# A graph and expert layer on one core: the scan over the nodes with six row buffers, its sums and the first edge steps in another order

## The chip, the cores and the metric

The kernel runs on one core of a Trainium2 chip. The core has five engines with queues of their own: TensorE (PE; PEld is its loading of weights), VectorE (DVE), ScalarE (ACT), GpSimd (POOL) and SyncE (SP), which here only starts transfers. Sixteen DMA engines move the data. The metric is device time of one execution in microseconds, the median of several. Before the change three runs gave 1457.95, 1454.62 and 1458.56 us, median 1457.95.

## The reference, cut to what matters

10,000 rows `x` of 512 numbers, 10,000 edges (`src`, `dst`, sorted by `dst`). The first layer works on the rows after a layer norm, `h`:

```python
xn  = batchnorm(h)                        # mean and variance of each column over all 10,000 rows
agg = segment_sum(xn[src], dst) / max(deg, 1)
conv_out = relu(agg @ W_conv + b_conv)
# attention with random features over the first 64 rows of h only (Wq, Wk, Wv, proj, Wo)
x = x + batchnorm(conv_out + h_attn + h)
# then a second layer norm and 8 experts with top-2 gate, F = 64, plus a shared expert
```

The batch norm's scale is multiplied into `W_conv`, so no edge can be convolved before the sums over all 10,000 rows are known. The change touches only the part up to that point.

## The kernel before

The program has three blocks one after the other: `scan_and_edges`, `combine_nodes` and `experts`. Only the first is changed. Each engine runs its own list of instructions in the order in which the code is written; semaphores tie the lists together. There is no scheduler.

**The scan.** The rows come in 20 "quads" J = 0 to 19 of 512 rows (the last has 272). For each quad:

- SP starts the load (`load_quad`, L289) into one of three slots of `node_x`, once PE and ACT are done with the quad three earlier (L286, L287). Behind it in the same queue goes a write of 1 MB of zeros to `gsum` (`zero`, L296), the table into which the edges will be summed.
- DVE takes mean and variance of each row (`node_statistics`, L541 to L547). POOL raises the variance to the power -1/2 (`node_rstd`, L370). DVE makes the shift (`node_shift`, L553). `node_affine` holds both, scale and shift of each row.
- PE adds up the scaled rows (`add_x`, L810), waiting for `rstd_ready` alone.
- ACT squares the normalised rows (`square`, L443) into four buffers `h_square`, one for each tile of the quad. POOL adds the squares up (`add_squares`, L378), except tile 0 of the even quads and the whole last quad, which PE adds (L818). ACT may write tile k again when the engine that sums tile k of the quad before is done. So tile 0 of an odd quad J waits for PE's sum of J - 1, which stands behind `add_x(J)` in PE's list.

POOL's list is: `node_rstd(J)`, then `add_squares(J-1)`. DVE's is: `node_statistics(J)`, then what quad J has of the attention (L690 to L749), then `node_shift(J)`.

**The attention** of the first 64 rows goes through the same lists, a piece with each quad: projections (L824), scores (L830), the largest score of a head (`peaks`, L579), exponentials on ACT (L450), features on DVE (L595), a reduction over partitions on POOL for quad 10 (L401), the products of keys and values (L887), and the output projection (L910).

**The edges** are taken in 40 steps of 256. POOL gathers their rows from `x` (`gather`, L384, two indirect transfers for each step) into a ring of six buffers `edge_x`; from quad 12 on one gather stands in each quad. DVE takes their statistics, POOL the power (L393), ACT normalises them and rounds them to a high part (`edge_h_and_high`, L462 and L468), DVE takes the low part (`edge_low`, L671). PE sums the rows with equal destination (`sum_by_destination`, L937, 16 matmuls) and multiplies by the weights (`convolve`, L951, 24 matmuls). POOL adds the result to `gsum` (L421).

**Between scan and edges.** ACT copies the two rows of sums out of PSUM (L504). PE turns them into columns and adds the partition sums of the shifts and squares with 16 small matmuls (L920 to L923). DVE makes the variance (L759 to L763), POOL its power (L411), DVE the scale (L767), ACT and DVE the scaled weights (L511, L771). `convolve(0)` comes behind `sum_by_destination(1)`, and that behind the wait for the weights.

## Time and profile before

| | |
|---|---|
| median of three runs | 1457.95 us (1454.62 to 1458.56) |
| the profiled execution: its own time, its span | 1452.97 us, 1451.2 us |
| start to the first convolution (scan, attention, sums) | 0 to 207.16 us |
| 40 edge steps | 207.16 to about 532 us |
| `combine_nodes` and `experts` | about 532 to 1451.2 us |
| PE busy, DVE, ACT, POOL, of the span | 88%, 63%, 44%, 42% |

The span is the profiler's own; 1.8 us of the execution lie around it. All figures below are of this one execution. Its time is lower than each of the three runs. PE is busy at 88% of the span, but much less before 207 us, where no engine is full and each waits for others in turn.

### The profile page before, as it was taken

How to read it: one execution, taken by the hardware profiler on the slowest of the kernel's cores; microseconds unless marked ns; L12 is line 12 of the kernel's file. 1: busy time of each engine (PE TensorE's matmuls, PEld its weight loads, DVE VectorE, ACT ScalarE, POOL GpSimd, SP SyncE). 2: the span in 40 equal slices, each digit the busy share in tenths (PEclk: the TensorE clock that was granted, in tenths of full speed). 3: DMA queues.
4: the chain of work that ended last, by engine and by line, in shares of the span. 5: the costliest groups of instructions: out<-in, count | busy, mean ns of one | idle time of the engine just before them, and what ended most of it. 6: DMA issues, size and time to landing. Idle time of an engine off the chain costs nothing. (4 is left out here: it accounts for less than half of the span.)

```text
span 1451.2 us, 16839 instructions
## 1 busy us (share of the span) xinstructions
PE 1278.7 (88%) x5443; PEld 861.4 (59%) x5443; DVE 915.3 (63%) x2347; ACT 633.4 (44%) x1032; POOL 616.0 (42%) x493
## 2 busy tenths in 40 slices
PE   5857689999999975999992699999999998999998
PEld 1213168777787751222221588888878887888886
DVE  6555757776676725565643767776666767766652
ACT  2434356555555623565650444334434433344431
POOL 5647827776676631000002344544444444444321
PEclk9987979999999986999995799999999999999999
DMA  9985908888778768999854113322223322322111
GB/s 330 330 262 175 317 13 142 151 142 146 138 138 139 124 71 287 348 325 308 304 210 161 71 59 116 114 91 87 88 88 108 112 99 95 107 87 81 45 59 45
DMA packets 118941, 221.73 MB, mean 153 GB/s; under 512 B 14432, under 2 KB 19580, under 8 KB 118862
## 3 DMA queue, kind: packets, MB, share of 16 engines
q1 hardware_dynamic: 100942, 178.69, 37.1%
q0 software_dynamic: 17920, 42.12, 16.7%
q8 instruction: 34, 0.56, 0.2%
q14 instruction: 45, 0.37, 0.1%
HBM read 137.05 MB, written 83.72 MB: 152 GB/s over the span
## 5 line engine op out<-in xcount | busy, mean ns | idle before, releaser
L1548 POOL TENSOR_TENSOR hid_low<-work,hid_high 128x512 fp32r<-128x512 f32 (+1 forms) x80 | 107.0, 1337 | 233.0 <-ACT hid_high L1587 233.0
L421 POOL DMA_INDIRECT gsum<-arena,scatter_at x80 | 128.9, 1612 | 104.3 <-DMA gsum<-arena,scatter_at 61.3
L1819 PE MATMUL bank<-y_high,w_in_high 128*128 128x512 f32 (+1 forms) x400 | 162.4, 406 | 1.4 <-DVE y_low L1682 1.4
L1856 PE MATMUL bank<-w_out_high,hid_high 128*128 128x512 f32 (+1 forms) x395 | 159.2, 403 | 0.7 <-issue 0.7
L1819 PE MATMUL bank<-y_high,w_in_low 128*128 128x512 f32 (+1 forms) x400 | 156.9, 392 | 0.0
L1819 PE MATMUL bank<-y_low,w_in_high 128*128 128x512 f32 (+1 forms) x400 | 156.8, 392 | 0.0
L1856 PE MATMUL bank<-w_out_high,hid_low 128*128 128x512 f32 (+1 forms) x395 | 156.0, 395 | 0.0
L1856 PE MATMUL bank<-w_out_low,hid_high 128*128 128x512 f32 (+1 forms) x395 | 155.6, 394 | 0.0
L810 PE MATMUL bank<-node_x,node_affine 128*1 128x512 f32 (+1 forms) x158 | 86.3, 697 | 54.4 <-POOL node_affine L370 54.4
L951 PE MATMUL bank<-w_low,sum_high 128*128 128x512 f32 x320 | 125.9, 393 | 0.0
L951 PE MATMUL bank<-w_high,sum_low 128*128 128x512 f32 x320 | 125.8, 393 | 0.0
L951 PE MATMUL bank<-w_high,sum_high 128*128 128x512 f32 x320 | 125.7, 393 | 0.0
L1523 POOL TENSOR_TENSOR z_in<-z_in,bn_rows 128x512 f32<-128x512 f32 (+1 forms) x79 | 115.4, 1491 | 7.8 <-DMA z_in<-zbuf 5.7
L443 ACT ACTIVATE h_square<-node_x,node_affine 128x512 f32<-128x512 f32 (+1 forms) x79 | 58.4, 804 | 121.5 <-PE bank L818 84.1
L1693 DVE TENSOR_TENSOR rows<-rows,bank 128x512 f32<-128x512 f32 (+1 forms) x79 | 53.8, 681 | 87.6 <-PE bank L1856 87.6
L937 PE MATMUL bank<-same,h_high 128*128 128x256 f32 x320 | 86.1, 303 | 22.4 <-DVE h_low L671 19.9
L1582 ACT ACTIVATE work<-bank,b_hidden 128x512 f32<-128x512 f32 (+1 forms) x80 | 54.1, 679 | 115.9 <-PE bank L1819 115.0
L1249 DVE SCALAR_TENSOR_TENSOR z_rows<-sum_in,h 128x512 f32<-128x512 f32 (+1 forms) x79 | 54.3, 687 | 66.0 <-ACT h L1166 65.9
L1648 DVE TENSOR_TENSOR rows<-rows,bn_rows 128x512 f32<-128x512 f32 (+1 forms) x79 | 95.2, 1205 | 0.0
L1155 POOL TENSOR_TENSOR rstd<-rstd,neg_half 128x4 f32<-128x4 f32 x1 | 1.0, 1042 | 214.7 <-DVE rstd L1303 214.7
L384 POOL DMA_INDIRECT edge_x<-in_x,src_col x80 | 80.9, 1012 | 23.5 <-issue 23.5
L378 POOL TENSOR_TENSOR h_sum<-h_sum,h_square 128x512 f32<-128x512 f32 x66 | 84.5, 1281 | 11.8 <-ACT h_square L443 4.7
(255 smaller groups left out, 2822.7 us busy)
## 6 DMA issues: line engine op xcount, KB each, us to landing
gsum<-zeros SPq DMA_DIRECT2D x20, 1032.0 KB, 11.0
sum_in<-gsum SPq DMA_DIRECT2D x19, 1032.0 KB, 8.3
node_x<-in_x SPq DMA_DIRECT2D x19, 1024.0 KB, 7.2
x_in<-in_x SPq DMA_DIRECT2D x19, 1024.0 KB, 10.3
zbuf<-z_rows SPq DMA_DIRECT2D x19, 1024.0 KB, 5.1
z_in<-zbuf SPq DMA_DIRECT2D x19, 1024.0 KB, 5.2
rows<-in_x SPq DMA_DIRECT2D x19, 1024.0 KB, 5.3
out<-rows SPq DMA_DIRECT2D x19, 1024.0 KB, 4.3
```

Of the source, the lines that this page charges most:

```text
L378: nc.gpsimd.tensor_tensor(h2_sum[:], h2_sum[:], h_square[:, k, :], ALU.add).then_inc(pool_squares, 1)
L384: nc.gpsimd.indirect_dma_start(edge_x[:, j % RING, b, :], None, x[:, :], bass.IndirectOffsetOnAxis(ap=src_col[:, 2 * j + b:2 * j + b + 1], ...
L421: nc.gpsimd.indirect_dma_start(gsum[:, :], bass.IndirectOffsetOnAxis(ap=scatter_at[:, j % 4, b:b + 1], axis=0), rows_out[:, j % 4, b, :], ...
L443: nc.scalar.activation(h_square[0:n, k, :], node_x[0:n, J % 3, k, :], ACT.Square, bias=node_affine[0:n, a, 1:2], scale=node_affine[0:n, a, ...
L810: last = nc.tensor.matmul(x_bank[0:1, :], node_affine[0:n, a, 0:1], node_x[0:n, J % 3, k, :], start=(a == 0), stop=(a == z.FULL), skip_gro ...
L937: last = nc.tensor.matmul(bank[2 * s + half][:, c % 2 * EDGES:(c % 2 + 1) * EDGES], part[:, s, a, c * P:(c + 1) * P], same[:, j % 3, a, :] ...
L951: last = nc.tensor.matmul(bank[4 + 2 * s + b][:], m[:, s, k, at], w[:, k, :], start=(k == 0 and m is sum_high and w is w_high), stop=(k == ...
L1523: nc.gpsimd.tensor_tensor(z_in[0:n, s, tile, :], z_in[0:n, s, tile, :], bn2_rows[0:n, 0, :], ALU.mult).then_inc(scaled, 1)
L1548: nc.gpsimd.tensor_tensor(hid_low[:, s, c, 0:width], product[:, c % 2, 0:width], hid_high[:, s, c, 0:width], ALU.subtract).then_inc(hid_lo ...
L1648: nc.vector.tensor_tensor(rows[0:n, r, tile, :], rows[0:n, r, tile, :], bn2_rows[0:n, 1, :], ALU.add).then_inc(x1_ready, 1)
L1819: last = nc.tensor.matmul(psum[:, 0:width], w[:, k, c * P:(c + 1) * P], m[:, s, k, 0:width], start=(k == 0 and m is y_high and w is w_in_h ...
L1856: last = nc.tensor.matmul(out_bank[tile % 2][0:n, :], m[:, s, k, at], w[:, k, :], start=(k == order[0] and m is hid_high and w is w_out_high),
```

## The change

In the scan:

- `node_x` and `edge_x` share one tensor, `ring`, of six slots of a quad. Quads 0 to 14 use slot J mod 6; quads 15 to 19 use slots 0, 1 and 2. Slots 3, 4 and 5 are the ring of gathered edges from quad 13 on. A quad up to 14 waits for the quad six earlier, one from 15 on for the quad three earlier.
- SP starts six loads ahead. The load stands ahead of the zeros of its iteration; quads 9 to 11 have zeros alone.
- Gathers start with quad 13 instead of 12, edge statistics with 15 instead of 14.
- Tile 0 of the even quads is squared into two buffers of its own, for PE, tile 0 of the odd ones into another, for POOL. No odd quad waits for PE any more.
- On DVE `node_shift(J-1)` stands right behind `node_statistics(J)`, ahead of the attention's piece of quad J. The shift of a quad is now behind the statistics of the next.
- On ACT `edge_h_and_high(0)` and `(1)` stand between the squares of quads 18 and 19.

Between scan and edges:

- The sum of squares that POOL holds is added by one matmul into the same PSUM row as PE's, ahead of the squares of quad 19. The 16 small matmuls become eight transposes and one matmul, and stand behind `sum_by_destination(0)`.
- `sum_by_destination(1)` stands ahead of the wait for the weights; `convolve(0)` is next behind it.
- On ACT `sums_high(0)` is ahead of the scaled weights; on DVE both `edge_low` and `scatter_index(0)` are ahead of the wait for the sums, `scatter_index(1)` and `edge_shifts(1)` behind the variance.

The diff, cut to its core:

```diff
+    LONG = 15
+    EARLIER = [J - 6 if J < LONG else J - 3 for J in range(QUADS)]
+    slot = [J % 6 if J < LONG else EARLIER[J] % 6 % 3 for J in range(QUADS)]
+    FIRST_GATHER = 13
+    def square_slot(J, k):
+        return k if k > 0 else (5 if J % 2 else J % 4 * 2)
...
         def load_quad(J):
-            s = J % 3
-            if J > 2:
-                sp.wait_ge(x_summed, J - 2)
-                sp.wait_ge(h_squared, tiles_until(J - 2))
+            s = slot[J]
+            if EARLIER[J] >= 0:
+                sp.wait_ge(x_summed, EARLIER[J] + 1)
+                sp.wait_ge(h_squared, tiles_until(EARLIER[J] + 1))
...
         for J in range(QUADS):
+            if 6 <= J + 6 < LONG:
+                load_quad(J + 6)
+            elif LONG <= J + 3 < QUADS:
+                load_quad(J + 3)
             zero(4 * J, 4)
-            if J + 3 < QUADS:
-                load_quad(J + 3)
...
     (POOL)
-            if J == 12:
-                pool.wait_ge(idx_ready, 1)
-            if 12 <= J < 12 + RING:
-                gather(J - 12)
+            if J == FIRST_GATHER:
+                pool.wait_ge(idx_ready, 2)
+                pool.wait_ge(x_summed, 12)
+                pool.wait_ge(h_squared, tiles_until(12))
+            if FIRST_GATHER <= J < FIRST_GATHER + RING:
+                gather(J - FIRST_GATHER)
...
     (ACT)
         for J in range(QUADS):
             square(J)
+            if J == QUADS - 2:
+                act.wait_ge(attention_over, 1)
+                edge_h_and_high(0)
+                edge_h_and_high(1)
...
         last.then_inc(sum_rows_ready, 1)
-        act.wait_ge(attention_over, 1)
-        edge_h_and_high(0)
-        edge_h_and_high(1)
+        sums_high(0)
         act.wait_ge(bn1_ready, 1)
...
     (DVE)
             node_statistics(J)
+            if J > 0:
+                node_shift(J - 1)
...
             if J == 18:
                 edge_shifts(0)
                 same_destination(0)
-                scatter_index(0)
-            node_shift(J)
-
+                edge_statistics(3)
+        node_shift(QUADS - 1)
...
     (PE)
+        pe.wait_ge(pool_squares, pool_squares_until(QUADS) + 1)
+        nc.tensor.matmul(square_bank[0:1, :], ones[:, 0:1], h2_sum[:], start=False, stop=False, skip_group_check=True
+                         ).then_inc(pe_squares, 1)
         add_squares(QUADS - 1)
...
         pe.wait_ge(attention_over, 1)
         sum_by_destination(0)
+        pe.wait_ge(shift_summed, 1)
+        pe.wait_ge(sum_rows_ready, 1)
+        for k in range(2):
+            for c in range(DC):
+                nc.tensor.transpose(bank[5][:, k * DC + c:k * DC + c + 1], sum_rows[:, k, c * P:(c + 1) * P],
+                                    ident[0:1, 0:1])
+        nc.tensor.matmul(bank[5][:, 2 * DC:2 * DC + 1], ones[:], shift_sum[:], start=True, stop=True
+                         ).then_inc(sums_ready, 1)
+        sum_by_destination(1)
         pe.wait_ge(w_low_ready, DC)
-        for j in range(STEPS):
+        convolve(0)
+        for j in range(1, STEPS):
```

DVE's list at quads 8 to 10, before: `q_peak` and `q_bias` close the attention's piece of quad 8, `arena` (TENSOR_SCALAR) is the features of quad 9, and each `node_affine` is the shift of one quad.

```order
L579 TENSOR_REDUCE q_peak<-bank 64x2 x4
L589 SCALAR_TENSOR_TENSOR q_bias<-q_norm,q_peak 64x8
L553 SCALAR_TENSOR_TENSOR node_affine<-node_mv,node_affine 128x4
L541 BN_STATS node_stats<-node_x 128x6 x4
L544 BN_AGGR node_mv<-node_stats 128x2 x4
L547 TENSOR_SCALAR node_var<-node_mv 128x4
L595 TENSOR_SCALAR arena<-arena 64x2048
L553 SCALAR_TENSOR_TENSOR node_affine<-node_mv,node_affine 128x4
L541 BN_STATS node_stats<-node_x 128x6 x4
```

The same place after:

```order
L604 TENSOR_REDUCE q_peak<-bank 64x2 x4
L614 SCALAR_TENSOR_TENSOR q_bias<-q_norm,q_peak 64x8
L566 BN_STATS node_stats<-ring 128x6 x4
L569 BN_AGGR node_mv<-node_stats 128x2 x4
L572 TENSOR_SCALAR node_var<-node_mv 128x4
L578 SCALAR_TENSOR_TENSOR node_affine<-node_mv,node_affine 128x4
L620 TENSOR_SCALAR arena<-arena 64x2048
L566 BN_STATS node_stats<-ring 128x6 x4
```

Between `q_bias` and the shift of quad 8 the statistics of quad 9 now stand; the features of quad 9 keep their place, and the shift of quad 9 has gone behind the statistics of quad 10.

PE's list from the last quad on, before (`node_affine`: the sums of `x`; `h_square`: squares; `same`: the sum by destination, of whose 16 matmuls the first stands here):

```order
L810 MATMUL bank<-node_x,node_affine 1x512 x7
L818 MATMUL bank<-h_square,ones 1x512 x4
L920 MATMUL bank<-ones,sum_rows 128x1
L921 MATMUL bank<-shift_sum,ones 128x1
L922 MATMUL bank<-ones,h_sum 128x1
L923 MATMUL bank<-ones,sum_rows 128x1
...
L937 MATMUL bank<-same,h_high 128x256
```

The same place after:

```order
L836 MATMUL bank<-ring,node_affine 1x512 x7
L844 MATMUL bank<-h_square,ones 1x512
L940 MATMUL bank<-h_sum,ones 1x512
L844 MATMUL bank<-h_square,ones 1x512 x3
L954 MATMUL bank<-same,h_high 128x256
...
L979 MATMUL bank<-ident,sum_rows 128x1 x8
L981 MATMUL bank<-shift_sum,ones 128x1
L954 MATMUL bank<-same,h_high 128x256
```

The small matmuls were four times the group of four; now nine instructions stand between the two sums by destination, and the matmul over `h_sum` has gone ahead of the last squares.

ACT's list from quad 12 on, before (`arena<-edge_x` and `h_high`: edge steps 0 and 1):

```order
L443 ACTIVATE h_square<-node_x,node_affine 128x512 x30
L443 ACTIVATE h_square<-node_x,node_affine 16x512
L504 ACTIVATE sum_rows<-bank 1x512 x2
L462 ACTIVATE arena<-edge_x,edge_shift,edge_rstd 128x512 x2
L468 ACTIVATE h_high<-arena 128x512 x2
L462 ACTIVATE arena<-edge_x,edge_shift,edge_rstd 128x512 x2
L468 ACTIVATE h_high<-arena 128x512 x2
L511 ACTIVATE w_high<-arena,bn 128x512 x4
L476 ACTIVATE sum_high<-bank 128x512 x4
```

The same place after:

```order
L467 ACTIVATE h_square<-ring,node_affine 128x512 x28
L486 ACTIVATE arena<-ring,edge_shift,edge_rstd 128x512 x2
L492 ACTIVATE h_high<-arena 128x512 x2
L486 ACTIVATE arena<-ring,edge_shift,edge_rstd 128x512 x2
L492 ACTIVATE h_high<-arena 128x512 x2
L467 ACTIVATE h_square<-ring,node_affine 128x512 x2
L467 ACTIVATE h_square<-ring,node_affine 16x512
L532 ACTIVATE sum_rows<-bank 1x512 x2
L500 ACTIVATE sum_high<-bank 128x512 x2
L537 ACTIVATE w_high<-arena,bn 128x512 x4
L500 ACTIVATE sum_high<-bank 128x512 x2
```

The eight instructions of edge steps 0 and 1 went ahead of the last three squares; two of the four `sum_high` went ahead of the scaled weights.

## Rows read from the trace of the kernel before

**Rows 1.** Stretches: start:end, length, busy us of PE, PEld, DVE, ACT, POOL, clock, DMA.
```profile
95.80:109.00 13.20, 0.03 (x1) 0.00 (x0) 2.88 (x10) 1.56 (x3) 0.49 (x2) 0.64 0.79 257
...
126.70:180.60 53.90, 38.75 (x117) 11.57 (x116) 36.69 (x105) 17.14 (x24) 43.56 (x38) 0.87 0.95 296
...
207.10:532.00 324.90, 304.96 (x1577) 256.59 (x1576) 218.95 (x660) 187.85 (x309) 211.30 (x163) 0.98 0.75 131
```

**Rows 2.** Waits: engine, line, releaser, total us, times, longest us.
```profile
SPq L287 <- ACT h_square L443: 117.0, 15, 20.7
...
ACT h_square L443 <- PE bank L818: 84.1, 10, 18.7
```

**Rows 3.** Timeline of PE, scan: start, length, engine, line, operation, count, idle before.
```profile
31.71 5.02 PE L810 MATMUL bank<-node_x,node_affine 128*1 128x512 f32 x8 [3.00 <-POOL node_affine L370]
...
74.23 3.59 PE L810 MATMUL bank<-node_x,node_affine 128*1 128x512 f32 x8
```

**Rows 4.** Timeline of DVE, the quads with attention.
```profile
77.20 2.46 DVE L541 BATCH_NORM_STATS2 node_stats<-node_x 128x6 f32<-128x512 f32 x4
...
83.14 1.94 DVE L595 TENSOR_SCALAR arena<-arena 64x2048 f32<-64x2048 f32 x1 [2.87 <-ACT arena L450]
...
85.01 1.22 DVE L553 SCALAR_TENSOR_TENSOR node_affine<-node_mv,node_affine 128x4 f32<-128x4 f32 x1
...
89.06 0.17 DVE L547 TENSOR_SCALAR node_var<-node_mv 128x4 f32<-128x4 f32 x1
...
121.93 1.61 DVE L595 TENSOR_SCALAR arena<-arena 64x2048 f32<-64x2048 f32 x1 [7.70 <-ACT arena L450]
```

**Rows 5.** Timeline of ACT, squares of quad 11.
```profile
116.09 2.93 ACT L443 ACTIVATE h_square<-node_x,node_affine 128x512 f32<-128x512 f32 x4 [18.73 <-PE bank L818]
```

**Rows 6.** Timeline of POOL, from the sums of quad 9 to the gathers.
```profile
90.30 5.50 POOL L378 TENSOR_TENSOR h_sum<-h_sum,h_square 128x512 f32<-128x512 f32 x4
...
101.55 0.39 POOL L401 PARTITION_ALL_REDUCE k_peak_all<-k_peak  x1 [5.76 <-issue]
...
108.90 1.05 POOL L370 TENSOR_TENSOR node_affine<-node_var,neg_half 128x4 f32<-128x4 f32 x1 [6.95 <-issue]
...
126.69 1.04 POOL L370 TENSOR_TENSOR node_affine<-node_var,neg_half 128x4 f32<-128x4 f32 x1 [0.73 <-DVE node_var L547]
...
144.52 0.96 POOL L384 DMA_INDIRECT edge_x<-in_x,src_col  x1 [0.30 <-issue]
...
180.63 0.86 POOL L370 TENSOR_TENSOR node_affine<-node_var,neg_half 128x3 f32<-128x3 f32 x1 [2.83 <-DVE node_var L547]
```

**Rows 7.** Timeline of all engines, end of the scan to the first convolution.
```profile
181.54 4.43 PE L810 MATMUL bank<-node_x,node_affine 128*1 128x512 f32 x6 [5.55 <-POOL node_affine L370]
...
187.02 2.22 ACT L443 ACTIVATE h_square<-node_x,node_affine 128x512 f32<-128x512 f32 x3 [5.97 <-PE bank L818]
...
190.80 1.06 ACT L504 ACTIVATE sum_rows<-bank 1x512 f32<-1x512 f32 x2 [1.56 <-PE bank L818]
...
191.77 1.50 ACT L462 ACTIVATE arena<-edge_x,edge_shift,edge_rstd 128x512 f32<-128x512 f32 x2
...
193.31 1.15 ACT L468 ACTIVATE h_high<-arena 128x512 fp32r<-128x512 f32 x2
...
197.40 0.17 DVE L759 COPY sums<-bank 128x8 f32<-128x8 f32 x1 [2.14 <-PE bank L923]
...
198.32 1.39 POOL L411 TENSOR_TENSOR var<-var,neg_half 128x4 f32<-128x4 f32 x1 [11.82 <-DVE var L763]
...
200.79 2.74 DVE L771 SCALAR_TENSOR_TENSOR w_low<-arena,bn,w_high 128x512 fp32r<-128x512 f32 x4 [0.88 <-ACT w_high L511]
...
203.44 1.28 DVE L680 TENSOR_TENSOR sum_low<-bank,sum_high 128x512 fp32r<-128x512 f32 x2
...
203.58 0.58 PE L937 MATMUL bank<-same,h_high 128*128 128x256 f32 x1 [2.50 <-DVE w_low L771]
...
207.16 0.63 PE L951 MATMUL bank<-w_high,sum_high 128*128 128x512 f32 x1
```

110 lines of the change are left out of this document (54 added, 56 removed).

## The prediction

> **What bounds the kernel now.** I read the busy shares first, then stretches, waits and the timelines of each engine. The reader is to see in [rows 1] that the 40 edge steps (207.1 to 532 us) have PE busy 305.0 of 324.9 us. Nothing in them or behind them is changed, so the change can only move the start of the first convolution, now at 207.16 us [rows 7]. What lies ahead is a relay. SP waits 117.0 us for squares before it may load, and ACT 84.1 us for PE's sum of the quad before, at most 18.7 at once [rows 2, 5]. That reads like much to win, but these waits run beside each other. What sets the pace differs by stretch:
>
> - to about 56 us PE's list, with the projections behind the sums; to 96 us the attention's relay;
> - 95.8 to 108.9 us the reduction over partitions, which holds POOL for 13.1 us (5.76 and 6.95 us of it before and behind its 0.39 us) [rows 6];
> - from 126.7 to 180.6 us POOL, busy 43.56 of 53.90 us, with DMA at 0.95 [rows 1];
> - from 180.6 us a serial chain to the first convolution, 26.5 us [rows 6, 7].
>
> **The change, part by part.** All times are positions in the one profiled execution.
>
> *Six slots alone: nothing.* A load three quads further ahead ends the wait for data, but in the stretch to 56 us PE's sums and projections follow each other without a gap from 31.71 us [rows 3]. Only their start moves: the statistics of quad 3 no longer wait for data, so PE starts at about 30.7. With 0.3 us from the shift that no longer stands ahead of the statistics of quad 7, I take 1.3 us won up to the query peaks, which end at 75.9 instead of 77.2. Bounds: 0 to 1.5 us.
>
> *The shift behind the next statistics: a loss at quads 9 and 10.* Now DVE's shift of quad 8 is at 77.1, its squares and exponentials on ACT take until DVE's features start at 83.14, and the statistics of quad 9 lie beside them, starting at 77.20 [rows 4]. After, the squares of quad 8 wait for those statistics: 75.9 + 3.1 (2.46 and the two small operations behind it) + 0.2 + 5.9 (squares and exponentials, 77.2 to 83.1) + 1.9 (features) = 87.0. The statistics of quad 10 follow at once, without the shift's 1.22 us, and end at 90.1, now 89.2 [rows 4]. The squares of quad 9 wait for them, so POOL adds them from 91.2, now 90.30 [rows 6]. Net so far: 0.9 us lost, and the reduction over partitions ends at 109.8 instead of 108.9. Queued behind it on POOL are the powers of quads 11 and 12, and for these wait ACT and PE.
>
> *Squares that no longer wait for PE: a gain at quad 11.* Now, after POOL is free at 108.90, the squares of quad 11 start only at 116.09, behind PE's sums of two kinds; the features are done at 123.5 and the power of quad 13 starts at 126.69: 17.8 us [rows 4 to 6]. After: power 1.05; POOL's three sums of quad 10, 4.1 (5.50 for four); the last square behind them 0.8; exponentials 3.0; features 1.6; statistics of quad 13 3.1; sum 13.7 us. The statistics of quad 12 are made meanwhile. Gain 4.1 us, power of quad 13 at 123.5. Bounds: 3 to 6.
>
> *Quads 13 to 19.* Now 53.9 us from one power to the other [rows 6]. POOL's own work after: six powers of 1.05, 21 sums of 1.37, one power for edges and six pairs of gathers instead of five. A gather is 0.96 and 0.30 us ahead of it [rows 6], a pair with its wait 2.35. Together 6.3 + 28.8 + 1.0 + 14.1 = 50.2. I add 2 us for quads in which DVE still waits for PE's attention products (13, 15 to 17). So 52.2 us, gain 1.7, last power at 175.7. Bounds: loss of 2 (DMA as full as now) to gain of 4.
>
> *The tail.* Now 26.5 us from the last power to 207.16. After: power 0.9 and PE's sums of quad 19 4.4 (181.0), square of quad 18 and the new matmul 1.9 (183.0). ACT meanwhile has squared quad 18 by 177 and makes edge steps 0 and 1, twice 1.50 + 1.15 = 5.3 us [rows 7], to 182.3, and only then squares quad 19 in 2.2 us (184.5). PE adds the last at 185.6; rows copied 186.8 (1.06). The sum by destination 0 runs beside the copy, 1.8 to 3.6 us by the clock (3.6 from 203.58 to 207.16 for the same 16 matmuls [rows 7]). Then eight transposes and one matmul. No transpose of one row is in the trace; the 16 small matmuls in their place lasted from the end of the copy at 191.9 to 197.4. Bounds 0 and 5.5; I take 1.5, below half because half of the instructions are one pass instead of two. Sums ready 189.6. DVE five small operations 1.1, POOL's power 1.4, scale 0.3, then weights: from 199.9 to 203.5 now, 3.6, at 196.0. `sum_low` of step 0, now hidden behind PE's second sum by destination, is late next: 1.28 us [rows 7]. First convolution at 197.4, tail 21.7 us, gain 4.8. `scatter_index(1)` lies beside POOL's power; were that cover gone it would cost its 1.2 us.
>
> *The clock.* The 16 matmuls of 256 columns from 203.58 to 207.16 took 0.224 us each [rows 7], which is the level of 1.2 GHz (0.213); over the edge steps the mean granted clock is 0.98 [rows 1]. So now the low level is mostly spent in that sum. After, PE idles some 5 us with its weights not ready, so the convolution itself starts at the low level. Four matmul pairs after an idle 3 us took 5.02 us, without idle 3.59 [rows 3]: 1.4 us. I charge 1.3.
>
> **Sum.** +1.3 - 2.2 + 4.1 + 1.7 + 4.8 - 1.3 = 8.4 us. Against the execution's own 1452.97 us (span 1451.2, 1.8 us around it) that is 1444.6. The median of the runs shown is 5.0 us above this execution, so I predict 1449 for a median.
>
> POOL and DVE stand in each other's way: a shift of 128 x 4 numbers took 1.22 us while POOL was at work [rows 4]. The Trainium skill, page "SBUF — State Buffer", section "SBUF: two separate sides", says that a VectorE operation with two SBUF inputs and a GpSimd one that reads SBUF exclude each other for a whole instruction, whoever starts first. By it the shift behind the statistics would meet POOL in the middle of a sum more often, and at quads 11 and 18 on the path: some 2.2 us less, a gain of 6.2. By the row alone the shift is issued right behind the variance, before POOL has the news of it.
>
> **The rivals.**
>
> - *PE keeps its clock, and the gaps close (gain 13 to 20 us, 1443).* With data always there, PE's sums may no longer fall to 1.2 GHz between quads. Four places on the path (quads 7, 11, 13, 19) would each give 1.4 us: 5.6 more, a gain of 14; with 1 us more from POOL in quads 13 to 19, 15: 1443. For it speaks that POOL is idle a fifth of that stretch [rows 1]; against it that PE's gaps come from waiting for the power, which the ring doesn't hasten.
> - *DMA is the bound of quads 13 to 19 (gain 0 to 4 us, 1455).* The engines moved 53.9 x 296 GB/s = 16 MB there at 0.95 [rows 1]. After, five loads, nine writes of zeros and twelve gathers are still to come at 123.5: again about 16 MB. Loads are behind zeros, as now. If the statistics wait for them, the 1.7 and most of the 4.1 go, and 3 us remain. Against it: a load has 8 to 11 us from issue to use, and the last zeros need not be there before 205.
> - *The reduction's code comes late (slower, 1462).* The 5.76 and 6.95 us around the 0.39 us of the reduction are no work of the operation. If they are a fetch by DMA, it shares the queue's engines, which moved 257 GB/s just then [rows 1]. After, SP has issued one load, four writes of zeros and `W_conv`, 6.2 MB, by 83 us, worth 16 to 20 us of DMA. Were both waits to double, 12.7 us would come on top: 8.4 gained becomes 4.3 lost, 1462 with the runs' offset. It decides from 8.4 us on. Against it: the backlog is nearly drained at 97, and DMA was just as busy before.
>
> **Chances.** Forecast 0.60 (gains of 4.4 to 13), more 0.17, DMA-bound or another reason for no change 0.17, slower 0.06. A measurement of this kernel tells 0.3%, 4.4 us, from no change. Faster by more than that 0.77, within it 0.17, slower 0.06. The range is 1440 to 1457: the upper end takes in most of the second rival, the lower most of the first.
>
> **What would show it.** In the profile after: PE's projections from about 38 to 56 us as now (step 1); the features of quad 9 start near 85, not 83 (the loss); the reduction near 102 with about the same two waits; squares of quad 11 within 5 us of POOL's return, and the power of quad 13 near 123; POOL busy over 85% from there to the last power near 176; the first convolution near 197, with `sum_low` as what it waits for, and matmuls of 0.63 us at its start. It is wrong if the first convolution is before 190 or after 203, or if the edge steps, which I hold to be 325 us, change their length.

## The result and the profile after

The changed kernel takes 1445.84 us (median of ten runs, 1440.52 to 1449.87); the kernel before, run beside it, 1455.73 us (ten runs, 1451.22 to 1458.56). The ratio is 0.9936, 95% interval [0.9921, 0.9952]: about 9.3 us faster, against 0.3% that can be told from no change. The profiled execution took 1444.52 us (span 1442.7); the forecast for it was 1444.6. For the median 1449 was forecast, 3.2 us above the measured one: that forecast added the 5.0 us by which three runs lay above the profiled execution, and ten runs lie only 2.8 us above it before and 1.3 us after. The steps were less exact than their sum, as follows.

The stretches of the kernel after that answer to [rows 1]: start:end, length, busy us of PE, PEld, DVE, ACT, POOL, clock, DMA share, GB/s.

```profile
95.26:108.96 13.70, 0.00 (x0) 0.00 (x0) 4.30 (x13) 2.93 (x4) 0.40 (x3) 0.62 0.51 181
122.13:175.05 52.92, 36.45 (x119) 9.80 (x117) 35.09 (x99) 18.81 (x26) 45.86 (x41) 0.90 0.89 291
197.00:522.00 325.00, 305.84 (x1572) 258.61 (x1573) 219.80 (x663) 185.83 (x307) 214.34 (x163) 0.97 0.74 131
```

The first row is the reduction over partitions with its two waits: for 13.7 us PE does nothing and no other engine is busy for more than 4.3 us, much as before. The second is quads 13 to 19, one microsecond shorter than before, with POOL busy 87%. The third lies in the edge steps, cut to the length of the row before: PE is busy 94% in both. From the first scatter to the last it is 324.0 us, 325.0 before.

The waits that answer to [rows 2]: total us, times, longest.

```profile
SPq L302 <- ACT h_square L467: 88.8, 11, 34.0
```
```profile
ACT h_square L467 <- DVE node_affine L578: 107.4, 19, 13.5
```

Before, ACT waited for the shift too:

```profile
ACT h_square L443 <- DVE node_affine L553: 34.5, 8, 10.7
```

ACT's 84.1 us of waiting for PE's sums are gone, and the wait for the shift has grown from 34.5 to 107.4 us. Together it was 118.6 us and is 107.4. Most of the wait has only been given another name, as the relay behind it is nearly as slow as before.

The timeline of PE that answers to [rows 3]: start, length, engine, line, operation, count, idle before.

```profile
30.91 4.94 PE L836 MATMUL bank<-ring,node_affine 128*1 128x512 f32 x8 [2.86 <-POOL node_affine L390]
...
79.68 3.59 PE L836 MATMUL bank<-ring,node_affine 128*1 128x512 f32 x8 [3.34 <-POOL node_affine L390]
```

PE starts quad 3 at 30.91 instead of 31.71 and takes 4.94 us for it, 5.02 before; at the full clock these eight take 3.59 us, as in the second row, the sums of quad 9.

The timeline of DVE in the quads with attention, as [rows 4]:

```profile
75.45 2.46 DVE L566 BATCH_NORM_STATS2 node_stats<-ring 128x6 f32<-128x512 f32 x4
...
78.44 0.15 DVE L578 SCALAR_TENSOR_TENSOR node_affine<-node_mv,node_affine 128x4 f32<-128x4 f32 x1
84.47 1.22 DVE L620 TENSOR_SCALAR arena<-arena 64x2048 f32<-64x2048 f32 x1 [5.87 <-ACT arena L474]
...
88.51 0.17 DVE L572 TENSOR_SCALAR node_var<-node_mv 128x4 f32<-128x4 f32 x1
88.59 0.15 DVE L578 SCALAR_TENSOR_TENSOR node_affine<-node_mv,node_affine 128x4 f32<-128x4 f32 x1
...
117.84 1.22 DVE L620 TENSOR_SCALAR arena<-arena 64x2048 f32<-64x2048 f32 x1 [6.56 <-ACT arena L474]
```

The shift of quad 8 stands at 78.44, behind the statistics of quad 9, and so the features of quad 9 start at 84.47 with DVE idle for 5.87 us before them. Before, they started at 83.14 after 2.87 us of idling [rows 4]: the wait doubled, as the price of the shift's new place.

ACT at the squares of quad 11, as [rows 5], and POOL, as [rows 6]:

```profile
111.31 2.22 ACT L467 ACTIVATE h_square<-ring,node_affine 128x512 f32<-128x512 f32 x3 [13.07 <-DVE node_affine L578]
114.11 0.81 ACT L467 ACTIVATE h_square<-ring,node_affine 128x512 f32<-128x512 f32 x1 [0.57 <-POOL h_sum L398]
```
```profile
89.75 5.51 POOL L398 TENSOR_TENSOR h_sum<-h_sum,h_square 128x512 f32<-128x512 f32 x4
101.55 0.40 POOL L421 PARTITION_ALL_REDUCE k_peak_all<-k_peak  x1 [6.29 <-issue]
108.96 1.05 POOL L390 TENSOR_TENSOR node_affine<-node_var,neg_half 128x4 f32<-128x4 f32 x1 [7.01 <-issue]
...
122.13 1.02 POOL L390 TENSOR_TENSOR node_affine<-node_var,neg_half 128x4 f32<-128x4 f32 x1 [0.54 <-DVE node_var L572]
...
175.05 0.90 POOL L390 TENSOR_TENSOR node_affine<-node_var,neg_half 128x3 f32<-128x3 f32 x1
```

The squares of quad 11 start at 111.31 instead of 116.09: they wait for the power that POOL raises at 108.96, and no longer for PE. The reduction stands at 101.55 in both traces, with 13.3 us of waiting around 0.40 us (12.7 before).

All engines from the end of the scan to the first convolution, as [rows 7]:

```profile
181.83 2.21 ACT L467 ACTIVATE h_square<-ring,node_affine 128x512 f32<-128x512 f32 x3
...
186.69 1.07 ACT L532 ACTIVATE sum_rows<-bank 1x512 f32<-1x512 f32 x2 [2.65 <-PE bank L844]
...
188.63 0.65 PE L979 MATMUL bank<-ident,sum_rows 1*128 1x1 f32 x8
...
189.21 0.38 PE L981 MATMUL bank<-shift_sum,ones 128*128 128x1 f32 x2
...
189.63 0.17 DVE L784 COPY sums<-bank 128x9 f32<-128x9 f32 x1 [5.82 <-PE bank L981]
...
195.58 1.28 DVE L705 TENSOR_TENSOR sum_low<-bank,sum_high 128x512 fp32r<-128x512 f32 x2
...
197.01 0.77 PE L968 MATMUL bank<-w_high,sum_high 128*128 128x512 f32 x1 [5.41 <-DVE sum_low L705]
...
200.13 0.63 PE L968 MATMUL bank<-w_low,sum_high 128*128 128x512 f32 x1
...
200.95 0.39 PE L968 MATMUL bank<-w_high,sum_high 128*128 128x512 f32 x1
```

The copy of the sums is at 189.63 instead of 197.40, the first convolution at 197.01 instead of 207.16. It waits for `sum_low`, and its first matmuls take 0.63 us, those from 200.95 on 0.39 us: the half clock level, then the full one.

**How positions are compared below.** Nine traces have the changed kernel's code up to the query peaks, and in them the peaks end between 73.8 and 78.1 us (the last section shows where they part). So this table gives the end of the peaks, and all other marks as distances. The distances vary less, but not by nothing: in the seven of these traces that have the same code up to power 11, but for the writes of zeros, it lies 32.8 to 33.8 us behind the peaks, and the two traces of the tail as before differ by 1.4 us in quads 13 to 19 and by 2.5 us in the tail. One pair of distances alone doesn't show a difference of 1 to 2 us. "Power J" is POOL's power of quad J. The last column is the ratio to the kernel before, run beside it.

| kernel | peaks end | to power 11 | power 11 to 13 | power 13 to 19 | power 19 to first convolution | from there to the first scatter | ratio, 95% interval |
|---|---|---|---|---|---|---|---|
| before | 76.8 | 32.1 | 17.8 | 53.9 | 26.5 | 7.9 | 1 |
| changed | 75.3 | 33.6 | 13.2 | 52.9 | 22.0 | 9.0 | 0.9936 [0.9921, 0.9952] |
| changed, second trace | 74.7 | 33.2 | 13.2 | 53.0 | 22.0 | 9.0 | 0.9924 [0.9902, 0.9946] |
| three slots | 79.3 | 34.9 | 13.2 | 52.7 | 23.1 | 9.1 | 0.995 [0.9931, 0.9968] |
| shift last | 75.4 | 32.3 | 14.4 | 51.6 | 20.7 | 9.6 | 0.9905 [0.9873, 0.9937] |
| four squares | 76.4 | 34.4 | 17.9 | 54.2 | 20.9 | 9.0 | 0.9967 [0.9954, 0.998] |
| tail as before | 75.0 | 33.6 | 13.2 | 52.9 | 29.0 | 7.3 | 0.9921 [0.9899, 0.9943] |
| tail as before, again | 78.0 | 32.8 | 13.2 | 51.5 | 26.5 | 7.7 | 0.9955 [0.994, 0.997] |
| exponentials first | 73.8 | 29.6 | 12.4 | 50.9 | 20.9 | 8.8 | 0.989 [0.9866, 0.9914] |
| reduction on PE | 78.1 | 19.9 | 17.3 | 52.6 | 20.8 | 9.3 | 0.9841 [0.9819, 0.9863] |
| zeros ahead | 77.0 | 33.7 | 13.2 | 52.8 | 22.0 | 9.0 | 0.9926 [0.9902, 0.995] |
| quiet reduction | 77.0 | 33.6 | 13.2 | 52.8 | 22.0 | 9.0 | 0.9927 [0.9902, 0.9952] |
| warm | 74.9 | 33.8 | 13.2 | 52.7 | 22.0 | 7.2 | 0.991 [0.989, 0.9931] |
| all four | 75.6 | 20.8 | 14.1 | 51.5 | 20.3 | 7.2 | 0.9793 [0.9773, 0.9813] |

From the first scatter (215.02 before, 206.03 after) to the end of the span these two traces need nearly the same: 1236.2 and 1236.7 us. So the 9.0 us at the first scatter are the gain of the profiled execution. That the two lengths agree so well is in part chance: all kernels have the same code behind the first scatter, and there their traces need 1225.0 to 1242.5 us, the second trace of the changed kernel 1233.4.

### The profile page after: what moved, and what is told of

Read it like the earlier page. It is cut to its first block and busy times, and to the rows that moved or that the text cites. A ratio compares the mean times of both kernels' runs of the same rounds, so it can differ in the third digit from the quotient of the medians.

```text
span 1442.7 us, 16796 instructions
## 1 busy us (share of the span) xinstructions
PE 1275.4 (88%) x5423; PEld 856.8 (59%) x5423; DVE 911.6 (63%) x2347; ACT 633.6 (44%) x1032; POOL 618.4 (43%) x493
## 3 DMA queue, kind: packets, MB, share of 16 engines
q0 software_dynamic: 17920, 42.12, 16.7%
## 5 line engine op out<-in xcount | busy, mean ns | idle before, releaser
L836 PE MATMUL bank<-ring,node_affine 128*1 128x512 f32 (+1 forms) x158 | 84.4, 683 | 57.7 <-POOL node_affine L390 57.7
L467 ACT ACTIVATE h_square<-ring,node_affine 128x512 f32<-128x512 f32 (+1 forms) x79 | 58.5, 803 | 110.9 <-DVE node_affine L578 107.4
L1276 DVE SCALAR_TENSOR_TENSOR z_rows<-sum_in,h 128x512 f32<-128x512 f32 (+1 forms) x79 | 54.2, 686 | 69.4 <-ACT h L1193 69.3
L404 POOL DMA_INDIRECT ring<-in_x,src_col x80 | 80.7, 1008 | 23.6 <-issue 23.2
```

Of the source, the lines that this page charges most:

```text
L404: nc.gpsimd.indirect_dma_start(edge_x[:, j % RING, b, :], None, x[:, :], bass.IndirectOffsetOnAxis(ap=src_col[:, 2 * j + b:2 * j + b + 1], ...
L467: nc.scalar.activation(h_square[0:n, square_slot(J, k), :], node_x[0:n, slot[J], k, :], ACT.Square, bias=node_affine[0:n, a, 1:2], scale=n ...
L836: last = nc.tensor.matmul(x_bank[0:1, :], node_affine[0:n, a, 0:1], node_x[0:n, slot[J], k, :], start=(a == 0), stop=(a == z.FULL), skip_g ...
```

## Experiments: one part of the change undone

These kernels are the changed one with one part put back. The first four ran together; beside them the kernel before took 1457.26 us.

**Three slots.** `node_x` and `edge_x` are tensors of their own again, a load waits for the quad three earlier and stays in front of the zeros; all else is as changed.

```diff
-    EARLIER = [J - 6 if J < LONG else J - 3 for J in range(QUADS)]
-    slot = [J % 6 if J < LONG else EARLIER[J] % 6 % 3 for J in range(QUADS)]
+    EARLIER = [J - 3 for J in range(QUADS)]
+    slot = [J % 3 for J in range(QUADS)]
...
```

> The changed kernel with three row buffers and an edge ring of its own, loads three quads ahead and behind the order of zeros as before; all other parts of the change stay. Theory (the ring holds nothing on the path): the first convolution stays at 197 to 199 us and the time within 2 us of the changed kernel. Rival (the six slots are what saves time): the first convolution moves to 201 to 206 us and half or more of the 9 us is lost. The wait of SP for squares returns in both cases.

Measured 1449.52 us, ratio 0.995 [0.9931, 0.9968]; first convolution at 203.19. DVE's timeline in this kernel, the waits of SP, then DVE's waits in the first 60 us:

```profile
42.89 2.47 DVE L559 BATCH_NORM_STATS2 node_stats<-node_x 128x6 f32<-128x512 f32 x4 [6.38 <-DMA node_x<-in_x]
```
```profile
SPq L300 <- ACT h_square L460: 124.1, 16, 16.9
```
```profile
DVE node_stats L559 <- DMA node_x<-in_x: 21.9, 5, 6.4
```

DVE waits 21.9 us for data in the first 60 us; in the changed kernel it is 3.4 us, once, and in the kernel before 11.9. PE started quad 3 at 30.74, in 3.59 us at full clock, just as in the second trace of the changed kernel (30.71, 3.60 us), and yet its peaks end at 79.3, there at 74.7. In all three traces with six slots in which these sums took 3.60 us the peaks end at 74.7 to 75.0, so the difference is 4.3 to 4.6 us; against the latest of all nine (78.1) it is 1.2 us. PE's sums of quad 6 start at 56.6 here and at 53.7 there, so 2.9 us of it are there at quad 6, behind DVE's waits for data. The code says why: the load into a slot waits for the squares of the old quad, these wait for its shift, and the shift stands now behind the statistics of the next quad, which themselves wait for data. So the ring is what makes the new order bearable. What it is worth with the old order was not run apart. The rival's positions came true, its time did not: of 9.3 us some 2 are lost, and the interval overlaps that of the changed kernel.

**Shift last.** The shift of quad J stands again at the end of quad J's work on DVE; six slots stay.

```diff
             node_statistics(J)
-            if J > 0:
-                node_shift(J - 1)
...
-        node_shift(QUADS - 1)
+            node_shift(J)
```

> The changed kernel with node_shift(J) again at the end of quad J's work on DVE, behind the attention's piece. Theory (the early shift costs at quads 9 and 10 and helps only from 13 on): quad 9's features start near 81 instead of 84.5, the reduction starts some 2 us earlier at most, and first convolution is within 3 us of 197. Rival (the shift's new place is the gain): the first convolution moves to 202 us or later, because each square waits for the attention's piece of its quad.

Measured 1444.13 us, ratio 0.9905 [0.9873, 0.9937]; first convolution at 194.44, first scatter at 203.99. DVE's timeline in this kernel:

```profile
75.52 0.15 DVE L578 SCALAR_TENSOR_TENSOR node_affine<-node_mv,node_affine 128x4 f32<-128x4 f32 x1
...
81.54 1.94 DVE L620 TENSOR_SCALAR arena<-arena 64x2048 f32<-64x2048 f32 x1 [2.87 <-ACT arena L474]
83.40 1.22 DVE L578 SCALAR_TENSOR_TENSOR node_affine<-node_mv,node_affine 128x4 f32<-128x4 f32 x1
```

The peaks end as in the changed kernel (75.4 and 75.3), but the features start 2.9 us earlier. Two thirds of that are eaten by what follows on DVE (a feature pass of 1.94 instead of 1.22 us, a shift of 1.22 us), and 1.3 us are left at power 11. By the first convolution it is 2.6 us. In this pair of traces the move of the shift costs 2 to 3 us of position, and the row at 81.54 shows where it begins. That the cost lasts is not shown: from the peaks to power 19 this kernel needs 98.3 us, the changed one 99.7, but the second trace of the tail as before, in which the shift has its new place, 97.5. And the 1.3 us of the tail (20.7 against 22.0) are no mark of the shift: three kernels with the shift in its new place, the four squares, the exponentials first and the reduction on PE, have a tail of 20.8 to 20.9 us. In time the two kernels cannot be told apart either: the intervals overlap. No run shows a return for the shift's new place.

**Four squares.** The four buffers of squares are shared by PE's and POOL's sums again.

```diff
     def square_slot(J, k):
-        return k if k > 0 else (5 if J % 2 else J % 4 * 2)
+        return k
```

> The changed kernel with the four square buffers of before, so that tile 0 of an odd quad waits again for PE's sum of the quad before. Theory: squares of quad 11 start near 117 instead of 111.3, the power of quad 13 starts 3 to 5 us later than 122.1, and the first convolution 3 to 5 us later than 197.0. Rival (POOL or the attention holds the pace there anyway): the power of quad 13 moves by less than 1 us and so does the first convolution.

Measured 1451.51 us, ratio 0.9967 [0.9954, 0.998]. ACT's timeline at quad 11 in this kernel:

```profile
118.20 2.93 ACT L467 ACTIVATE h_square<-ring,node_affine 128x512 f32<-128x512 f32 x4 [18.66 <-PE bank L844]
```

The wait for PE is back to 18.66 us (18.73 before [rows 5]), power 11 to power 13 takes 17.9 us instead of 13.2, and quads 13 to 19 another 1.3 us. That is 6 us of position, more than the 3 to 5 expected, a little of it given back in the tail. In time it is 0.3 to 0.4% of 1450, 4 to 6 us. The own buffers are the largest of the parts whose return was run.

**The tail as before**, run twice. Order and code from quad 18 to the first convolution are those of the kernel before: the 16 small matmuls, edge steps 0 and 1 on ACT behind the sums, `sum_by_destination(1)` behind the wait for the weights.

```diff
     (ACT)
-            if J == QUADS - 2:
-                act.wait_ge(attention_over, 1)
-                edge_h_and_high(0)
-                edge_h_and_high(1)
...
+        act.wait_ge(attention_over, 1)
+        edge_h_and_high(0)
+        edge_h_and_high(1)
...
     (PE)
-        sum_by_destination(1)
         pe.wait_ge(w_low_ready, DC)
-        convolve(0)
-        for j in range(1, STEPS):
+        for j in range(STEPS):
```

> The changed kernel with the whole path between scan and edges as before (16 small matmuls, second sum by destination behind the wait for the weights, edge steps 0 and 1 behind the last squares). Theory: last power at 175 as in the changed kernel, first convolution 26 us behind it, near 201.5, but its first matmuls at the full clock sooner, so 3 to 4 us lost of the 9. Rival (the tail is where all of the gain is): 6 us or more lost.

Measured 1446.12 us, ratio 0.9921 [0.9899, 0.9943]: no worse than the changed kernel in time, although its first scatter is at 210.97, 5 us later; 3 to 4 us lost were expected. The profile shows why it settles nothing: its edge steps, from first to last scatter, took 321.6 us, those of the changed kernel's profile 324.0, and its tail had PE at the half clock for the last squares (5.44 us for eight, 3.68 in the run below). So it was run once more, with more repetitions and beside the changed kernel.

> The changed kernel itself once more, to stand beside the others of this call. All theories: 9 us under the kernel before, first convolution near 197.

The changed kernel, run again: 1440.10 us where the kernel before took 1451.58, ratio 0.9924 [0.9902, 0.9946]. Peaks at 74.7, first convolution at 196.06, all distances within 0.5 us of the first trace.

> The changed kernel with the path between scan and edges as before, a second time and with more runs. In the first look its first scatter was 4.9 us later than the changed kernel's, its median not. Theory (the tail's gain reaches the end; the first look's medians scattered): 3 to 5 us slower than the changed kernel in this call. Rival (what the tail wins is given back in the edge steps, which are held by the scatters): within 1.5 us of the changed kernel, with the edge steps shorter by 3 us or more in this profile too.

Measured 1443.54 us, ratio 0.9955 [0.994, 0.997], 3.4 us slower than the changed kernel beside it; the intervals just overlap. From its timeline:

```profile
192.83 0.17 DVE L784 COPY sums<-bank 128x8 f32<-128x8 f32 x1 [4.00 <-PE bank L948]
...
199.00 0.39 PE L962 MATMUL bank<-same,h_high 128*128 128x256 f32 x1 [2.50 <-DVE w_low L796]
```

Power 19 to the copy of the sums is 17.4 us, in the changed kernel 14.6; from the copy to the first convolution 9.2 instead of 7.4. To the first scatter it is 34.2 against 31.0, which is 3.2 us, and the time says 3.4. So in this pair the new tail is worth 3.2 us net: 4.5 up to the first convolution, less 1.3 behind it. The first trace gives 5.3 us net, and its time nothing. The tail's several edits were not run apart.

## Experiments: the waits that stay

The next kernels ask what bounds the changed kernel between 75 and 175 us. They change its order or one operation and keep what is computed.

**Exponentials first.** At quads 8 and 11 ACT takes the exponentials ahead of the squares, so that the chain from the peaks through the features does not pass the statistics and the shift.

```diff
         for J in range(QUADS):
+            if J == 8:
+                exponentials(0)
+            if J == 11:
+                exponentials(1)
             square(J)
...
-            if J == 8:
-                exponentials(0)
-            if J == 11:
-                exponentials(1)
```

> The changed kernel with ACT's exponentials of quads 8 and 11 ahead of the squares of that quad instead of behind. Theory (quads 8 to 13 are paced by the attention's relay, in which these squares stand): features of quad 9 start near 79 instead of 84.5, the reduction near 97, the power of quad 13 at 115 to 118 instead of 122, first convolution at 190 to 193. Rival (POOL's reduction is tied to something else, as it began at 101.55 us in both kernels): the reduction stays near 101.5 and the gain is under 2 us.

Measured 1434.49 us (before 1451.58), ratio 0.989 [0.9866, 0.9914]. ACT's timeline, then POOL's:

```profile
74.38 2.99 ACT L474 ACTIVATE arena<-bank,q_bias 64x256 f32<-64x256 f32 x8 [4.36 <-DVE q_bias L614]
77.45 2.93 ACT L467 ACTIVATE h_square<-ring,node_affine 128x512 f32<-128x512 f32 x4
```
```profile
95.63 0.39 POOL L421 PARTITION_ALL_REDUCE k_peak_all<-k_peak  x1 [5.66 <-issue]
103.44 1.05 POOL L390 TENSOR_TENSOR node_affine<-node_var,neg_half 128x4 f32<-128x4 f32 x1 [7.42 <-issue]
```

The exponentials are issued 0.5 us behind the peaks instead of 6.1 (81.46 in the changed kernel), the features start at 77.4, the reduction moves from 101.55 to 95.63, and power 13 to 115.84. Counted from the peaks, 4.0 us are won at power 11, 4.8 at power 13 and 8 at the first convolution; the time is 5.6 us below the changed kernel's beside it, with intervals that just overlap. The features and the first convolution came earlier than expected (79 and 190 to 193). So the reduction stands where it does because of the relay ahead of it, and the squares between peaks and exponentials were a large piece of that relay.

**The reduction on PE.** The largest score over the 64 rows is found with one transpose, a maximum on DVE and one matmul with a diagonal, in place of the reduction over partitions on POOL.

```diff
     (POOL)
-            if J == 10:
-                pool.wait_ge(k_peaks, 1)
-                nc.gpsimd.partition_all_reduce(k_peak_all[:], peak[1][:], SEQ, RMAX).then_inc(k_peak_ready, 1)
     (PE)
+                nc.tensor.transpose(bank[4][0:H, 0:SEQ], peak[1][:], ident[0:SEQ, 0:SEQ]).then_inc(h64_transposed, 1)
+                pe.wait_ge(h64T_ready, 2)
+                nc.tensor.matmul(bank[4][0:SEQ, SEQ:SEQ + H], ones[0:H, 0:SEQ], k_diag[:], start=True, stop=True
+                                 ).then_inc(k_peak_ready, 1)
     (DVE)
+                o.then(nc.vector.tensor_reduce(k_col[:], bank[4][0:H, 0:SEQ], AX_X, ALU.max))
+                nc.vector.tensor_scalar(k_diag[:], ident[0:H, 0:H], k_col[:], None, ALU.mult).then_inc(h64T_ready, 1)
...
```

> The changed kernel with the maximum over partitions of the keys' scores made by PE and DVE (transpose, reduce, diagonal times ones) instead of POOL's reduction. Theory (POOL stands still for 13 us there and everything waits): the power of quad 11 near 96 instead of 109, the power of quad 13 near 113 instead of 122, first convolution near 188 to 190, 7 to 9 us faster than the changed kernel. Rival (DMA is the bound of quads 13 to 19, so what is won before is lost there): power of quad 13 earlier as said, but the last power less than 3 us earlier.

Measured 1427.33 us (before 1451.58), ratio 0.9841 [0.9819, 0.9863], 12.8 us below the changed kernel beside it; 7 to 9 had been expected. POOL's timeline in this kernel:

```profile
92.53 5.50 POOL L398 TENSOR_TENSOR h_sum<-h_sum,h_square 128x512 f32<-128x512 f32 x4
98.00 1.01 POOL L390 TENSOR_TENSOR node_affine<-node_var,neg_half 128x4 f32<-128x4 f32 x1
...
115.25 1.02 POOL L390 TENSOR_TENSOR node_affine<-node_var,neg_half 128x4 f32<-128x4 f32 x1 [4.16 <-DVE node_var L569]
```

Power 11 follows the sums without a gap, 13.7 us earlier as counted from the peaks. Of this 4.1 us are given back by power 13, which now waits 4.16 us for DVE's statistics: POOL is no longer late, the chain of exponentials and features is. At the first convolution 11.1 us remain. In positions alone the second trace of the changed kernel is 7.3 us behind, because the peaks of this run ended at 78.1 and not 74.7. The time shows more than that, 12.8; the rest is behind the first scatter (from there to the end 1227.6 us here, 1233.4 there), where the code is the same. Why it is shorter here is open.

**Zeros ahead** and **quiet reduction** ask whether DMA has a part in the waits or in quads 13 to 19. The first has all writes of zeros issued by quad 11, so that DMA is full during the reduction and half empty later. The second issues none with quads 8 to 11 and makes up for them at the end.

```diff
 (zeros ahead)
-            zero(4 * J, 4)
+            if J < 12:
+                zero(4 * J, 4)
+            if J == 11:
+                for i in range(12, QUADS):
+                    zero(4 * i, 4)
+                zero(4 * QUADS, z.ZT - 4 * QUADS)
```
```diff
 (quiet reduction)
-            zero(4 * J, 4)
+            if J < 8 or J > 11:
+                zero(4 * J, 4)
+            if J == QUADS - 1:
+                for i in range(8, 12):
+                    zero(4 * i, 4)
```

> The changed kernel with all the writes of zeros of quads 12 to 19 and the rest (8.5 MB) issued with those of quad 11, so that DMA is full through the reduction on POOL and half empty in quads 13 to 19. Theory (neither the reduction's waits nor quads 13 to 19 hang on DMA): POOL's two waits around the reduction stay at 6 to 7.5 us, the last power within 1.5 us of 175, no change in time beyond 2 us. Rival (DMA is the bound of quads 13 to 19): the last power 3 us or more earlier relative to the power of quad 13 than 52.9 us. Rival (the reduction's code comes by DMA and waits for it): its two waits together 3 us or more longer than 13.3.

> The changed kernel with the writes of zeros of quads 8 to 11 (4.2 MB) moved behind those of the last quad, so that DMA is nearly idle while POOL makes the reduction. Theory: the waits around the reduction stay at 6 to 7 us each; the first scatter is not later, as the last zeros land by about 190. Rival (the code load shares the engines with the zeros): the two waits shrink by 2 us or more together and everything behind them comes earlier by as much.

Measured 1438.76 and 1439.12 us (before 1450.19), ratios 0.9926 [0.9902, 0.995] and 0.9927 [0.9902, 0.9952], both those of the changed kernel. The stretches of the reduction and of quads 13 to 19, and POOL around the reduction, with the zeros ahead:

```profile
95.00:109.00 14.00, 1.26 (x17) 1.07 (x16) 6.18 (x19) 2.93 (x4) 2.19 (x3) 0.68 1.06 381
122.00:175.00 53.00, 38.04 (x131) 11.34 (x130) 36.62 (x106) 17.58 (x24) 45.70 (x40) 0.90 0.53 173
```
```profile
102.91 0.39 POOL L425 PARTITION_ALL_REDUCE k_peak_all<-k_peak  x1 [5.97 <-issue]
110.72 1.05 POOL L394 TENSOR_TENSOR node_affine<-node_var,neg_half 128x4 f32<-128x4 f32 x1 [7.42 <-issue]
```

and with the quiet reduction:

```profile
95.00:109.00 14.00, 1.23 (x17) 1.06 (x16) 6.17 (x19) 2.93 (x4) 2.18 (x3) 0.67 0.00 0
122.00:175.00 53.00, 37.82 (x131) 11.35 (x130) 36.58 (x105) 17.57 (x24) 45.83 (x40) 0.90 0.86 282
```
```profile
102.69 0.40 POOL L425 PARTITION_ALL_REDUCE k_peak_all<-k_peak  x1 [5.76 <-issue]
110.62 1.05 POOL L394 TENSOR_TENSOR node_affine<-node_var,neg_half 128x4 f32<-128x4 f32 x1 [7.54 <-issue]
```

The columns are as in the first fence of this part. With 381 GB/s beside them the two waits are 5.97 and 7.42 us; with none, 5.76 and 7.54. And quads 13 to 19 take 52.8 us with DMA at 0.53 as with DMA at 0.86. In both kernels the last power is 1.5 to 1.6 us later than in the changed one, as the peaks already are. Neither the waits nor that stretch hang on DMA.

**Warm.** Six matmuls that nothing reads stand between `sum_by_destination(1)` and the wait for the weights, so that PE does not idle there.

```diff
         sum_by_destination(1)
+        for i in range(WARM):
+            nc.tensor.matmul(bank[7][:], ones[:], zeros[:, 0, 0:D], start=True, stop=True)
         pe.wait_ge(w_low_ready, DC)
         convolve(0)
```

> The changed kernel with six idle matmuls (512 columns, fp32, result not used) on PE between the second sum by destination and the wait for the weights, some 5.1 us of work in a gap of 5.5. Theory (the convolution starts at 1.2 GHz because PE stood idle): its first matmuls take 0.39 instead of 0.63 us, first scatter 1.5 to 2 us earlier against the first convolution (7.3 instead of 9.0 us behind it). Rival (the level there is set by something else): the first nine matmuls stay at 0.63 us.

Measured 1435.66 us (before 1450.19), ratio 0.991 [0.989, 0.9931]. PE's timeline in this kernel:

```profile
190.98 5.32 PE L986 MATMUL bank<-zeros,ones 128*128 128x512 f32 x12
196.55 0.47 PE L969 MATMUL bank<-w_high,sum_high 128*128 128x512 f32 x1 [0.26 <-DVE sum_low L706]
196.86 0.39 PE L969 MATMUL bank<-w_low,sum_high 128*128 128x512 f32 x1
```

The extra matmuls fill 5.32 us of what was a gap of 5.41 us. The first convolution starts no later, its second matmul takes 0.39 us instead of 0.63, and the first scatter follows after 7.2 us instead of 9.0. That is 1.8 us, more than the 1.3 that I charged. In time it is 3.1 and 3.5 us less than the two kernels above, which ran beside it (1438.76, 1439.12), with overlapping intervals.

**All four** puts together the exponentials first, the reduction on PE, the shift last and the warm matmuls.

> Changed kernel plus four edits together: exponentials ahead of squares, the maximum over partitions on PE and DVE, node_shift at the end of its quad, six idle matmuls before the first convolution. Theory (the relay, the reduction and the shift are separate stretches of one chain, and POOL is next): power of quad 13 near 105 to 108, last power near 158, first convolution 178 to 182, 28 to 32 us faster than the kernel before. Rival (with the relay gone POOL's own work of quads 0 to 12 is the bound, about 6 us a quad): power of quad 13 not before 112 and no more than 3 us faster than the version with the reduction on PE alone.

Measured 1418.82 us (before 1450.19), ratio 0.9793 [0.9773, 0.9813]: 31.4 us below the kernel before and about 20 below the changed one, the best version of this study. POOL's timeline:

```profile
96.38 1.02 POOL L391 TENSOR_TENSOR node_affine<-node_var,neg_half 128x4 f32<-128x4 f32 x1 [4.66 <-DVE node_var L570]
...
110.50 1.01 POOL L391 TENSOR_TENSOR node_affine<-node_var,neg_half 128x4 f32<-128x4 f32 x1
```

Power 13 came at 110.50 and power 19 at 162.03, later than I had put them in the expectation: with the reduction gone the relay ahead of power 11 is again the bound (POOL waits 4.66 us for the statistics of quad 11), so the gains of the parts do not add up. Nor is it the rival's case, as the time is 7 us further below its kernel before than with the reduction on PE alone. Counted from the peaks, the four together bring 14.9 us at the first convolution and 16.7 at the first scatter. The time is some 3 us better than that; as with the reduction on PE, what lies behind the first scatter was shorter (1225.0 us, 1229.9 with the zeros ahead, which ran beside it), and why is open.

## Why the prediction was right in its sum, and where its steps were off

The terms of the sum against what the two traces show, from the table above:

| step | predicted | measured |
|---|---|---|
| start of PE's chain, up to the peaks | +1.3 | +1.5 |
| shift behind the next statistics, to the end of the reduction | -2.2 | -1.5 |
| squares of quad 11, power 11 to 13 | +4.1 | +4.6 |
| quads 13 to 19 | +1.7 | +1.0 |
| tail, power 19 to first convolution | +4.8 | +4.6 |
| clock at the first convolution | -1.3 | -1.2 |
| sum | 8.4 | 9.0 |

The measured column is the difference of two single traces, and part of the agreement is luck. The peaks of the kernel before end at 76.8 in its one trace, those of the nine traces with the changed code at 73.8 to 78.1, on the mean at 76.0. So the +1.5 of the first line could have been anything from +3.0 to -1.3, and no run shows the +1.3 that was forecast. The steps behind the peaks gave 7.5 us, forecast were 7.1, with misses of up to 0.7 in both directions that nearly cancel.

- *Six slots alone: nothing.* This is the step that failed. The prediction priced the ring by the order before, where PE's stretch to 56 us had no gap [rows 3], and then moved the shift without asking what that does to the loads. With three slots and the moved shift the peaks come 4.3 to 4.6 us later than in the traces with the same start. No row of the kernel before could show this wait; but the two lines of code could: SP waits for squares, squares for the shift, the shift for the next quad's data. The total was not hurt, since the ring was in the change: luck, as far as this step goes.
- *The shift.* Its sign was right and its size too large. The features of quad 9 started at 84.47, not 85.1, and took 1.22 us, not the 1.9 of [rows 4], since POOL was idle then. The variance of quad 10 ended at 88.7 instead of 90.1. Half a microsecond of that was then lost in the reduction, whose first wait was 6.29 us instead of 5.76, so that it stood at 101.55 as before. The single experiment gives 1.3 us at power 11 as the cost, and 2.6 at the first convolution, but traces with one and the same code differ by as much, and half of the 2.6 lies in the tail. Its size stays open; nothing shows a return for the move.
- *Squares of quad 11.* Right in mechanism and nearly in size: 13.2 us against 13.7 worked out, power 13 at 122.13 against 123.5. With four buffers the 17.9 us are back.
- *Quads 13 to 19.* 52.9 against 52.2 us. I had added 2 us for waiting on attention products. It was more: PE stood idle 5.00 us before the sums of quad 15 (4.14 before) and then did them in 6.35 us (5.29 before, 3.59 at the full clock), and DVE waited 8.13 us for the output projection at 151.53, 5.5 before. In the second trace of the tail as before these sums took 4.90 us, and the stretch 51.5. POOL was busy 87% of the stretch; over 85% had been named.
- *The tail.* 22.0 against 21.7 us. Eight transposes and the matmul took 1.0 us (bounds 0 and 5.5, taken 1.5). ACT's row copy waited for PE's last squares, as worked out, but until 186.69 and not 185.6. `sum_low` was late next, as said.
- *The clock.* Nine matmuls of the convolution at the half level, as the row at 200.13 against that at 200.95 shows. The warm run gives 1.8 us as the whole price, against 1.2 that is the difference to the kernel before, where the half level fell mostly on the sum by destination.

The rivals. *DMA is the bound of quads 13 to 19* is refuted: the stretch is 52.8 us at 173 as at 282 GB/s. What spoke for it was 0.95 busy in [rows 1]; a share near one says that DMA was used, not that anyone waited for it. *The reduction's code comes late* is refuted in the form in which it was put: the two waits sum to 13.3 us with no DMA at all and to 13.4 with 381 GB/s. What they are is not shown by any run, only that they come with this operation and go with it. The Trainium skill, page "GPSIMD Engine Reference", section "Instruction dispatch", says that the first call of a freshly loaded kernel costs about 6 us for its code, with no instruction in the profile; by that rule the first wait would be about 6 us, and the traces agree (5.66 to 6.81 us in twelve). *PE keeps its clock* happened in places: the sums of quad 9 took 3.59 us instead of 5.29 (79.68 in the timeline of PE), those of quad 13 3.59 instead of 5.07. But quads 11 and 15 took 6.31 and 6.35 us, 5.13 and 5.29 before, and of the 5.6 us that the rival had promised nothing is seen in the distances.

On POOL and DVE standing in each other's way, the two answers that I had weighed were both half right. The shift behind the variance took 0.15 us at 78.44, 88.59 and 121.96, and 0.17 at quad 18, where I had feared for the path. But the shift of quad 11, which had to wait for the power and was issued as POOL's sums began, took 1.24 us:

```profile
110.04 1.24 DVE L578 SCALAR_TENSOR_TENSOR node_affine<-node_mv,node_affine 128x4 f32<-128x4 f32 x1 [3.71 <-POOL node_affine L390]
```

By the Trainium skill, page "SBUF — State Buffer", section "SBUF: two separate sides", such operations exclude each other for a whole instruction, and the one begun first has its way; the trace agrees at quad 11, and at quad 18 the two did not meet, as the shift at 173.58 came behind POOL's sums, over at 172.59. The 1.1 us cost next to nothing: three squares of quad 11 began behind the shift, at 111.31, but the fourth waited for POOL's sums until 114.11, and these do not hang on the shift. Before, this shift took 1.24 us too, at 109.98. Where the features met POOL's sums, at 117.84, they took their 1.22 us, and POOL's four sums 6.57 us instead of 5.50.

## What to carry to other kernels

In a relay of engines, price a buffer and an order together: I had priced the ring at nothing by the old order, and with the new one its lack moved the peaks by 4.3 to 4.6 us; the wait between them can be read from who waits for whom, before any trace shows it. Ask of the longest wait what the engine does for the time it stands still: the 13 us around a 0.4 us reduction were in the first trace, and replacing the operation gave more (12.8 us) than the whole change did (9.3 us). Put the link that others wait for ahead of the one that only has to be done: exponentials before squares gave 5.6 us in time and 8 in position for two moved lines.

## What the runs showed of the hardware that I had not expected

- **The granted clock does not change at the same place in each run.** The sums of quad 3, the same eight instructions at nearly the same time (30.7 to 32.4 us), took 3.60, 4.94, 5.07 or 5.29 us in different runs. The peaks, 44 us later, ended between 73.8 and 78.1 us in kernels that are the same up to there. In the edge steps the granted clock of a trace was between 0.98 and 1.00, and the distance from the first scatter to the last 317.0 to 327.7 us (324.0 and 320.2 in the two traces of the changed kernel). One trace's positions say nothing about 2 us, and distances from a mark behind the disturbance little about 1 us.
- **The reduction over partitions costs some 13 us of POOL** for 0.39 us of work: 5.66 to 6.81 us before it and 6.65 to 7.83 us behind it in the twelve traces that have it, and neither in the kernel that has it on PE. With 0 and with 381 GB/s of DMA beside it the two waits sum to 13.3 and 13.4 us.
- **Idle matmuls in a gap pay.** Filling 5.3 us in which PE had nothing to do brought 1.8 us in the matmuls behind the gap.
- **The same kernel differs by half a per cent between groups of runs on different chips.** The kernel before took 1457.3, 1451.6 and 1450.2 us beside the three groups of experiments, each on another chip. A ratio is made from runs of one group; medians of different groups are not compared. Whether it is the chip or the time was not tested.
